# Batch 0's x1 transposed by the matrix engine, w_out's loads and scales set apart, x1's normalisation one step sooner

## Chip, core and metric

The kernel runs on one core of a Trainium2 chip. The metric is device time in microseconds (us) of one launch; three runs of the kernel before have a median of 2111.44 us (2109.45 to 2113.09). The engines are called PE (matrix multiply; PEld is its weight load), DVE (vector), ACT (scalar and activation functions), POOL (general purpose) and SP (which here only issues transfers). Banks are the eight PSUM banks into which PE writes.

## What is computed

The input x is 4 images of 64 x 64 positions with 384 channels, float32. The reference, cut to what matters:

```python
x = x + conv(_ln_c(x), w1, b1, w2, b2)      # spectral block
t = x.reshape(4, 4096, 384)                 # "x1" in the kernel
t = t + ffn(_ln_t(t), in_weight, in_bias, out_weight)

def conv(x):   # real 2-D Fourier transform over the 64 x 64 positions
    xf = rfft2(x)
    # per frequency: two complex block-diagonal layers (8 blocks of 48), gelu between
    return irfft2(softshrink(layer2(gelu(layer1(xf))), 0.01))

def ffn(x):    # 384 -> 1536 -> 384
    return gelu(x @ in_weight.T + in_bias) @ out_weight.T
```

## The kernel before

**Work items.** The tokens are cut into 32 batches of 512 (8 an image; PER_IMG is 8), each of 4 tiles of 128 tokens (TPB is 4). Every piece of work is an item such as (HD, group, part); each engine walks the same list of items in the same order and does its own share of each, so the list fixes the order on every engine, and semaphores alone tie the engines together. An engine that waits holds up everything behind it in its own list, and SP's list is where all transfers stand.

**The part ahead of the main loop** (`prologue`) does image 0's spectral block alone, since nothing else can run yet: 8 loads and W transforms, then 8 steps over groups of frequencies. A step s holds the H transform of group s (HD, evacuated by ACT line 1012 and DVE line 836 into `gf`), a shuffle of `gf` into `l1in` by 8 transfers in two halves (SH, line 538), layer 1 of group s-1 (L1; ACT 1019 gives `o`), its split (LO, `l2in`, ACT 1025 or POOL 691 and then DVE 845), layer 2 of group s-2 (L2; ACT 1034, then DVE 863 gives `z`) and the inverse H transform of group s-3 (IH, PE line 1219, stored by line 554). Between these stand items for the weights: w_in is loaded in 4 pieces (WL, line 600), w_out in 4 pieces of 576 KB (WOL, line 604), DVE takes each piece's largest magnitude (MG 0 to 7, line 803, `quarter_max`), POOL takes the maximum over partitions (`gmax`, line 716), DVE makes the scales from it in ten small chained instructions (lines 821 to 831; both are one item, SC), POOL scales and splits w_out in 36 instructions (WO, lines 700 to 706) and PE transposes w_in (WT, line 1237).

**Batch 0's x1.** After the inverse W transform (IW) DVE adds the residual, takes statistics (line 889, 894; AG), POOL makes the factor (681 to 685), DVE normalises into `x3n` (NX, line 903), ACT rounds to float16 (`x3s` high, line 1084) and DVE subtracts for the low part (line 909; both XH), and SP transposes both halves by two transfers (XT, line 610) into `xT16`, which the first matmuls of the feed-forward part read (`mm_up`, line 1307).

**The main loop** runs 32 batches of 12 steps. A step is `mm_up` (nine matmuls of 512 columns into bank 0), then a slot for side work, then `mm_down` of two steps earlier (twelve matmuls, line 1319), then a second slot. ACT's gelu (line 1129) empties bank 0 and the next `mm_up` waits for it. In the slots of images 0 to 2 the spectral block of the next image is fitted by a planner (`slots`); the items for the next batch's x1 stand at fixed places (`fixed`): IW at steps 5 and 6, AG at the second slot of step 7, NX of step 8, XH at the first slot of step 9, XT at its second. At the first batch of an image all of these come one step later (`new`).

Of the kernel before, what the change touches and what calls it, by code (L numbers as in the profile page):

```python
# [53 lines left out]
WD, HD, L1, L2, IH, IW, WT = "W-DFT", "H-DFT", "L1", "L2", "inverse H", "inverse W", "weight transpose"  # L54
# [8 lines left out]
WL, WOL, MG, SC, WO, SW, SS = (  # L63
    "w_in load", "w_out load", "magnitude", "scales", "w_out split", "small magnitudes", "small scales")
PAIRED = (WD, IH, IW)
ON_PE = PAIRED + (HD, L1, L2, NHD, NL1, NL2, WT)
# [24 lines left out]
def prologue():  # L91
    out = [(XL, n, 0) for n in range(PBUF)]
    out += [(ST, 0, 0), (ST, 1, 0), (NM, 0, 0), (ST, 2, 0), (NM, 1, 0)]
    for n in range(PER_IMG):
# [11 lines left out]
        if n == PER_IMG - 1:  # L106
# [4 lines left out]
    extra = {1: [(WL, 0, 0), (WL, 1, 0)], 2: [(WL, 2, 0), (WL, 3, 0)], 3: [(WOL, 0, 0), (WOL, 1, 0)],  # L111
             4: [(WOL, 2, 0), (WOL, 3, 0)], 5: []}
    for i in range(8):
        extra[3 + i // 3] += [(MG, i, 0)]
    extra[5] += [(SC, 0, 0)]
# [25 lines left out]
    out += [(XH, 0, 0), (XT, 0, 0), (ST, n, 0), (NM, n, 0)]  # L141
# [7 lines left out]
def fixed(n):  # L149
# [5 lines left out]
    if nxt < NBATCH:  # L155
# [5 lines left out]
        out[7 + new, 1] = [(AG, nxt, 0)]  # L161
        out[8 + new, 1] = [(NX, nxt, 0)]
        out[9 + new, 0] = [(XH, nxt, 0)]
        out[9 + new, 1] = [(XT, nxt, 0)]
# [135 lines left out]
def metaformer(nc, x, w1, b1, w2, b2, w_in, b_in, w_out, dft, dft16, signs, ones, out):  # L300
# [6 lines left out]
    start = [i.kind for i in PRO].index(SC)  # L307
# [18 lines left out]
    with ExitStack() as ctx:  # L326
# [128 lines left out]
        xs_hi, xs_lo, xT_in = sem("xs_hi"), sem("xs_lo"), sem("xT_in")  # L455
        up_done, gelu_done, h_hi, h_lo, down_done, out_done = (sem(n) for n in (
# [22 lines left out]
        def _(sp):  # L479
# [126 lines left out]
            def transpose_x(n):  # L606

                for s, split in ((0, xs_hi), (1, xs_lo)):
                    sp.wait_ge(split, (n + 1) * TPB)
# [49 lines left out]
        def _(pool):  # L659
# [48 lines left out]
            def work(i):  # L708
# [22 lines left out]
        def _(dve):  # L731
# [197 lines left out]
            def work(i):  # L929
# [54 lines left out]
        def _(act):  # L984
# [253 lines left out]

# [170 lines left out]
```

## Time and profile before

| | before |
|---|---|
| median of three runs | 2111.44 us |
| the profiled execution: its time, its span | 2110.6 us, 2108.8 us |
| PE busy | 1998.4 us, 95% |
| DVE, ACT, POOL busy | 1187.8, 855.7, 166.7 us |
| first matmul of the feed-forward part | at 210.6 us |
| mean granted clock of PE | 0.981 |

The span runs from the first to the last instruction; the 1.8 us around it are not shown by the profile. The granted clock is a share of 2.4 GHz: 1.00 is the upper level and 0.50 the lower (1.2 GHz). Busy shares are averages: before 211 us PE works on image 0 alone and waits often, after it PE is full nearly everywhere.

### The profile page before, as it was taken

The page shows a single profiled execution, that of the slowest core. Times are in us where ns is not written, and L with a number is a line of the kernel's source. Part 1 is how long each engine was busy: PE and PEld are TensorE (multiplying, and loading weights), DVE is VectorE, ACT ScalarE, POOL GpSimd, SP SyncE. Part 2 cuts the span into 40 slices and gives each one's busy share as a digit, 9 for nine tenths or more (in the row PEclk, how much of TensorE's full clock was granted, in tenths as well). Part 3 has the DMA queues.
Part 4 walks back from the last instruction along what each step waited for, and adds up shares of the span by engine and source line. Part 5 has one row for each costly group of instructions (what it writes and reads, how often), then busy time and mean ns, then how long its engine had stood idle before and what let it go on. Part 6 is the DMA issues. An engine that isn't in the chain of part 4 may idle for free.

```text
span 2108.8 us, 34482 instructions
## 1 busy us (share of the span) xinstructions
PE 1998.4 (95%) x13732; PEld 1114.9 (53%) x13732; DVE 1187.8 (56%) x2370; ACT 855.7 (41%) x1417; POOL 166.7 (8%) x293
## 2 busy tenths in 40 slices
PE   3685999999999999999999999999999999999999
PEld 1564445555555446556555456555555545555554
DVE  7577675556556675455566555555445444545543
ACT  6566554444443444344455334344344222222221
POOL 2235120000000120000011000000000000000000
PEclk8798999999999999999999999999999999999999
DMA  8766363433334563243443344332333222222320
GB/s 270 207 192 182 123 202 98 121 97 95 100 100 114 165 181 85 91 128 110 112 140 121 105 120 124 87 94 84 104 98 91 61 60 61 60 60 60 72 64 31
DMA packets 236428, 235.66 MB, mean 112 GB/s; under 512 B 118232, under 2 KB 227946, under 8 KB 236268
## 3 DMA queue, kind: packets, MB, share of 16 engines
q1 hardware_dynamic: 234644, 233.43, 38.8%
q8 instruction: 109, 1.79, 0.4%
q14 instruction: 51, 0.42, 0.1%
q10 hardware_dynamic: 1624, 0.03, 0.0%
HBM read 106.79 MB, written 75.50 MB: 86 GB/s over the span
## 4 chain that ended last, share of the span: by engine, by line
PE 84%; DMA 4%; SPq 3%; DVE 3%; ACT 2%; issue 2%; POOL 1%; DVEq 0%; ACTq 0%; POOLq 0%
PE bank L1307 33%; PE bank L1319 33%; PE bank L1155 9%; PE bank L1219 4%; PE bank L1145 4%; DMA l1in<-gf 2%; SPq L538 2%; DMA region_in<-x3s 1%; SPq L610 1%; DVE stats L744 1%; ACT stage_x L990 1%; ACT x3s L1084 0%; SPq L528 0%; DVE y L793 0%; POOL rstd L671 0%
## 5 line engine op out<-in xcount | busy, mean ns | idle before, releaser
L1319 PE MATMUL bank<-wout_hi,region_out 128*128 128x384 f16 x3072 | 813.7, 327 | 1.8 <-DVE x L926 1.8
L1307 PE MATMUL bank<-region_in,win_hi 128*128 128x512 f16 x2304 | 688.4, 380 | 21.0 <-DMA region_in<-x3s 19.2
L1129 ACT ACTIVATE region_out<-bank,bin_sb,down 128x512 f32<-128x512 f32 x384 | 298.1, 776 | 763.1 <-PE bank L1307 761.8
L1319 PE MATMUL bank<-wout_lo,region_out 128*128 128x384 f16 x1536 | 500.9, 326 | 0.0
L1319 PEld LDWEIGHTS bank<-wout_hi,region_out 128*128 128x128 f16 x3072 | 300.2, 98 | 269.6 <-issue 73.0
L1307 PE MATMUL bank<-region_in,win_lo 128*128 128x512 f16 x1152 | 438.0, 380 | 0.0
L917 DVE TENSOR_SCALAR region_out<-region_out,up 128x512 f16<-128x512 f32 x384 | 183.8, 479 | 297.9 <-ACT region_out L1129 297.8
L1307 PEld LDWEIGHTS bank<-region_in,win_hi 128*128 128x128 f16 x2304 | 217.2, 98 | 245.5 <-issue 30.0
L919 DVE SCALAR_TENSOR_TENSOR region_out<-region_out,up 128x512 f16<-128x512 f32 x384 | 288.5, 751 | 13.7
L1319 PEld LDWEIGHTS bank<-wout_lo,region_out 128*128 128x128 f16 x1536 | 150.6, 98 | 90.0 <-issue 0.3
L1307 PEld LDWEIGHTS bank<-region_in,win_lo 128*128 128x128 f16 x1152 | 112.8, 98 | 136.9 <-issue 1.4
L845 DVE SCALAR_TENSOR_TENSOR l2in<-o,sinv,l2in 96x512 f16<-96x512 f32 x128 | 97.8, 765 | 139.8 <-ACT l2in L1025 138.3
L836 DVE SCALAR_TENSOR_TENSOR gf<-bank,gf 96x512 f16<-96x512 f32 x128 | 87.4, 684 | 113.0 <-ACT gf L1012 112.8
L884 DVE TENSOR_TENSOR x<-bank,x 128x384 f32<-128x384 f32 x128 | 65.4, 552 | 141.0 <-PE bank L1145 141.0
L1019 ACT ACTIVATE o<-bank,l_down 96x512 f32<-96x512 f32 x128 | 86.3, 679 | 101.4 <-PE bank L1155 89.2
L1155 PE MATMUL bank<-l1in,w 97*96 97x256 f16 x768 | 104.8, 276 | 19.6 <-DMA l1in<-gf 19.5
L681 POOL TENSOR_TENSOR vpe<-mv,row 128x4 f32<-128x4 f32 x32 | 6.8, 212 | 1456.6 <-DVE mv L894 1456.5
L1155 PEld LDWEIGHTS bank<-mats,cols 128*96 128x96 f16 x1584 | 107.5, 127 | 24.7 <-issue 10.3
L863 DVE SCALAR_TENSOR_TENSOR z<-bank,lam,relu 128x384 f32<-128x384 f32 x128 | 77.9, 613 | 75.1 <-ACT relu L1034 75.0
L1012 ACT ACTIVATE gf<-bank 96x512 f16<-96x512 f32 x128 | 75.2, 589 | 99.3 <-PE bank L1155 84.6
L1155 PE MATMUL bank<-mats,cols 128*96 128x128 f16 x1584 | 113.2, 224 | 2.3 <-DMA cols<-spectrum_w 2.2
L1034 ACT ACTIVATE relu<-bank,lam 128x384 f32<-128x384 f32 x128 | 72.9, 578 | 96.0 <-PE bank L1155 95.4
(92 smaller groups left out, 1537.0 us busy)
## 6 DMA issues: line engine op xcount, KB each, us to landing
x<-x_dram SPq DMA_DIRECT2D x34, 768.0 KB, 4.8
spectrum_w<-y SPq DMA_DIRECT2D x32, 768.0 KB, 5.3
cols<-spectrum_w SPq DMA_DIRECT2D x64, 384.0 KB, 4.5
l1in<-gf SPq DMA_DIRECT2D x256, 96.0 KB, 2.6
inverse_h<-y SPq DMA_DIRECT2D x62, 384.0 KB
region_in<-inverse_h SPq DMA_DIRECT2D x62, 384.0 KB
out_dram<-x SPq DMA_DIRECT2D x31, 768.0 KB, 3.6
stage_x<-x_dram SPq DMA_DIRECT2D x29, 768.0 KB, 5.8
```

The costliest lines, as they stand in the source:

```text
L836: dve.scalar_tensor_tensor(lo, bk[0:PAIR, :].rearrange("p (r f) -> p r f", r=2), G_SCALE, hi, ALU.mult, ALU.subtract).then_inc(g_evac, 1)
L845: dve.scalar_tensor_tensor(lo, o1[0:PAIR, q % 2].rearrange("p (n f) -> p n f", n=2), sinv[0:PAIR, 0:1], hi, ALU.mult, ALU.subtract).then_i ...
L863: dve.scalar_tensor_tensor(z[:, m, hb * 4 * PAIR:(hb + 1) * 4 * PAIR], bk[:, 0:4 * PAIR], lam[:, 0:1], relu[:, q % 2], ALU.add, ALU.min).t ...
L917: dve.tensor_scalar(h16[i][:, 0], h32[i], up[:, 2:3], None, ALU.mult).then_inc(h_hi, 1)
L919: dve.scalar_tensor_tensor(h16[i][:, 1], h32[i], up[:, 2:3], h16[i][:, 0], ALU.mult, ALU.subtract).then_inc(h_lo, 1)
L1019: act.activation(o1[0:PAIR, q % 2], bk[0:PAIR, :], ACT.Gelu, scale=l1_down[0:PAIR, :]).then_inc(l1_act, 1)
L1129: act.activation(h32[m % HBUF], bank[0][:, 0:NT], ACT.Gelu, bias=bin_sb[:, m:m + 1], scale=down[:, 0:1]).then_inc(gelu_done, 1)
L1145: pe.matmul(banks[h2][to, 0:C], mat[rows, rows], src(th, h2)[rows], start=True, stop=True, tile_position=(h2 * HT, th * HT)).then_inc(done, 1)
L1155: mm = pe.matmul(dst, a[:, sa], b[:, sb], start=i == 0, stop=i == 2)
L1219: mm = pe.matmul(banks[du][:, 0:C].rearrange("p (n c) -> p n c", n=NB), mat[rows, r], z4[rows, r], start=r == 0, stop=last, tile_position= ...
L1307: mm = pe.matmul(bank[0][:, 0:NT].rearrange("p (t n) -> p t n", t=TPB), w[:, k, hid], xa[:, s, :, k], start=(i == 0), stop=(i == last))
L1319: mm = pe.matmul(bank[2 + t][:, 0:C], h16[m % HBUF][:, s, t * P:(t + 1) * P], w[:, m], start=(m == 0 and part == 0), stop=(m == MT - 1 and ...
```

## The change

1. **Loads and magnitudes.** In steps 3 and 4 the two pieces of w_out no longer stand ahead of the step's shuffle: the second piece of each step now lies between the shuffle's halves, and some magnitudes come earlier.
2. **Scales.** The maximum over partitions stays where it was, as an item GM on POOL alone; DVE's ten scale instructions (SC) move from step 5 to the beginning of step 6.
3. **Batch 0's transpose.** XH and XT of batch 0 go. For each of 4 tiles PE makes three 128 x 128 transposes of the normalised float32 values into a bank (item XP), ACT copies the bank as float16 into `xT16`, DVE subtracts for the low part, and `mm_up` waits for DVE. SP's two transfers and all that stood behind them on SP lose this wait.
4. **Main loop.** AG, NX, XH and XT move one step earlier in every batch; IW stays.

```diff
@@ prologue
-    extra = {1: [(WL, 0, 0), (WL, 1, 0)], 2: [(WL, 2, 0), (WL, 3, 0)], 3: [(WOL, 0, 0), (WOL, 1, 0)],
-             4: [(WOL, 2, 0), (WOL, 3, 0)], 5: []}
-    for i in range(8):
-        extra[3 + i // 3] += [(MG, i, 0)]
-    extra[5] += [(SC, 0, 0)]
+    extra = {1: [(WL, 0, 0), (WL, 1, 0)], 2: [(WL, 2, 0), (WL, 3, 0)],
+             3: [(WOL, 0, 0), (MG, 0, 0), (MG, 1, 0), (WOL, 1, 0), (MG, 2, 0)],
+             4: [(WOL, 2, 0), (MG, 3, 0), (MG, 4, 0), (WOL, 3, 0), (MG, 5, 0)],
+             5: [(MG, 6, 0), (MG, 7, 0), (GM, 0, 0)], 6: [(SC, 0, 0)]}
...
-    out += [(XH, 0, 0), (XT, 0, 0), (ST, n, 0), (NM, n, 0)]
+    out += [(XP, 0, t) for t in range(TPB)] + [(ST, n, 0), (NM, n, 0)]
@@ fixed
-        out[7 + new, 1] = [(AG, nxt, 0)]
-        out[8 + new, 1] = [(NX, nxt, 0)]
-        out[9 + new, 0] = [(XH, nxt, 0)]
-        out[9 + new, 1] = [(XT, nxt, 0)]
+        out[6 + new, 1] = [(AG, nxt, 0)]
+        out[7 + new, 1] = [(NX, nxt, 0)]
+        out[8 + new, 0] = [(XH, nxt, 0)]
+        out[8 + new, 1] = [(XT, nxt, 0)]
@@ POOL
-                if i.kind == SC:
+                if i.kind == GM:
                     pool.wait_ge(amax_ready, 3)
@@ DVE
+            def first_x1_low(t, bk):
+                hi, lo = (xT16[0][:, i, t].rearrange("p k n -> p (k n)") for i in range(2))
+                dve.wait_ge(xp_hi, t + 1)
+                dve.tensor_tensor(lo, bk[:, 0:C], hi, ALU.subtract).then_inc(xp_lo, 1)
@@ ACT
+            def first_x1_high(t, bk):
+                act.wait_ge(xp_done, t + 1)
+                act.activation(xT16[0][:, 0, t].rearrange("p k n -> p (k n)"), bk[:, 0:C], ACT.Copy).then_inc(xp_hi, 1)
@@ PE
+            def first_x1_transpose(t, bk):
+                pe.wait_ge(t_norm, t + 1)
+                for k in range(KT):
+                    mm = pe.transpose(bk[:, k * P:(k + 1) * P], x3n[:, t, k * P:(k + 1) * P], ident)
+                mm.then_inc(xp_done, 1)
...
             def mm_up(n, m):
                 c = n * MT + m
-                if m == 0:
-                    pe.wait_ge(xT_in, (n + 1) * 2 * DMA)
+                if n == 0 and m == 0:
+                    pe.wait_ge(xp_lo, TPB)
+                elif m == 0:
+                    pe.wait_ge(xT_in, n * 2 * DMA)
```

SP's list at step 4 of the part ahead of the main loop, before (a row is a line of the kernel, what is written and from what; the shuffle is `l1in<-gf`, eight transfers in one row):

```order
38 L528 DMA cols<-spectrum_w 64x4x768 x2
39 L554 DMA inverse_h<-y 128x2x384
40 L604 DMA region_out<-w_out_dram 128x3x384
41 L554 DMA inverse_h<-y 128x2x384
42 L604 DMA region_out<-w_out_dram 128x3x384
43 L538 DMA l1in<-gf 48x2x512 x8
```

The same place now:

```order
39 L529 DMA cols<-spectrum_w 64x4x768 x2
40 L555 DMA inverse_h<-y 128x2x384
41 L605 DMA region_out<-w_out_dram 128x3x384
42 L555 DMA inverse_h<-y 128x2x384
43 L539 DMA l1in<-gf 48x2x512 x4
44 L605 DMA region_out<-w_out_dram 128x3x384
45 L539 DMA l1in<-gf 48x2x512 x4
```

One piece of w_out has moved from ahead of the shuffle's first half to behind it.

DVE's list at steps 5 and 6, before: the last magnitude, then the scales in the middle of layer 2's `z`:

```order
97 L803 TENSOR_REDUCE quarter_max<-region_out 128x1
98 L808 TENSOR_REDUCE amax<-quarter_max 128x1 x2
99 L808 TENSOR_REDUCE amax<-bin_sb 128x1
100 L836 SCALAR_TENSOR_TENSOR gf<-bank,gf 96x2x256
101 L845 SCALAR_TENSOR_TENSOR l2in<-o,sinv,l2in 96x512
102 L863 SCALAR_TENSOR_TENSOR z<-bank,lam,relu 128x384
103 L821 SCALAR_TENSOR_TENSOR bound<-gmax 128x1
...
112 L831 TENSOR_SCALAR down<-down,pow 128x1
113 L845 SCALAR_TENSOR_TENSOR l2in<-o,sinv,l2in 96x512
114 L863 SCALAR_TENSOR_TENSOR z<-bank,lam,relu 128x384
115 L836 SCALAR_TENSOR_TENSOR gf<-bank,gf 96x2x256
```

And now:

```order
102 L864 SCALAR_TENSOR_TENSOR z<-bank,lam,relu 128x384
103 L846 SCALAR_TENSOR_TENSOR l2in<-o,sinv,l2in 96x512
104 L864 SCALAR_TENSOR_TENSOR z<-bank,lam,relu 128x384
105 L837 SCALAR_TENSOR_TENSOR gf<-bank,gf 96x2x256
106 L846 SCALAR_TENSOR_TENSOR l2in<-o,sinv,l2in 96x512
107 L822 SCALAR_TENSOR_TENSOR bound<-gmax 128x1
...
116 L832 TENSOR_SCALAR down<-down,pow 128x1
117 L837 SCALAR_TENSOR_TENSOR gf<-bank,gf 96x2x256
```

The ten scale instructions stand four instructions later; the second `z` no longer waits behind them.

SP's list where batch 21's x1 is transposed (line 610), before:

```order
283 L554 DMA inverse_h<-y 128x2x384 x2
284 L538 DMA l1in<-gf 48x2x512 x4
285 L610 DMA_TRANSPOSE region_in<-x3s 128x12x128 x2
286 L538 DMA l1in<-gf 48x2x512 x4
287 L586 DMA region_in<-inverse_h 64x1536 x2
```

And now:

```order
287 L555 DMA inverse_h<-y 128x2x384 x2
288 L611 DMA_TRANSPOSE region_in<-x3s 128x12x128 x2
289 L539 DMA l1in<-gf 48x2x512 x8
290 L587 DMA region_in<-inverse_h 64x1536 x2
291 L616 DMA out_dram<-x 128x4x384
```

The transposes stand ahead of both halves of that shuffle, where they stood between them.

## Rows read from the trace of the kernel before

**Rows 1.** The page: span, and PE's busy time with its share of the span.

```profile
span 2108.8 us, 34482 instructions
PE 1998.4 (95%) x13732; PEld 1114.9 (53%) x13732; DVE 1187.8 (56%) x2370; ACT 855.7 (41%) x1417; POOL 166.7 (8%) x293
```

**Rows 2.** PE's waits, whole run: waited for, us in total, times, longest.

```profile
PE bank L1307 <- DMA region_in<-x3s: 19.2, 4, 14.4
...
PE bank L1319 <- DVE x L926: 1.8, 1, 1.8
```

**Rows 3.** Chain that ended last, from 112 us: start, us, what.

```profile
119.49 1.01 SPq L604
...
123.71 6.42 DMA l1in<-gf
...
141.20 0.17 DVE bound L821
...
143.19 0.65 DVE l2in L845
```

**Rows 4.** PE in time, 122 to 149 us: start, duration, what, [idle before, releaser].

```profile
123.69 0.87 PE L1155 MATMUL bank<-mats,cols 128*96 128x128 f16 x12
124.50 1.56 PE L1219 MATMUL bank<-z,mats 64*128 64x384 f32 x8
...
130.26 1.48 PE L1155 MATMUL bank<-l1in,w 97*96 97x256 f16 x12 [2.38 <-DMA l1in<-gf]
...
138.55 1.83 PE L1219 MATMUL bank<-z,mats 64*128 64x384 f32 x8 [1.85 <-DVE z L863]
...
144.51 2.93 PE L1219 MATMUL bank<-z,mats 64*128 64x384 f32 x8 [2.69 <-DVE z L863]
147.37 1.51 PE L1155 MATMUL bank<-mats,cols 128*96 128x128 f16 x12
```

**Rows 5.** Stretches of 2 us: busy time of each engine, PE's granted clock, transfer share, GB/s.

```profile
124.00:126.00 2.00, 2.00 (x20) 1.12 (x17) 1.91 (x3) 0.92 (x2) 0.76 (x1) 1.00 1.05 388
140.00:142.00 2.00, 1.82 (x14) 1.30 (x12) 0.66 (x5) 0.00 (x0) 0.38 (x1) 0.50 0.00 0
```

**Rows 6.** POOL in time, 134 to 164 us.

```profile
140.79 0.38 POOL L716 PARTITION_ALL_REDUCE gmax<-amax  x1 [6.00 <-issue]
148.75 0.58 POOL L700 TENSOR_SCALAR region_out<-region_out,up 128x384 f32<-128x384 f32 x1 [7.58 <-issue]
...
157.01 1.04 POOL L691 TENSOR_TENSOR l2in<-o,sinv 96x512 f16<-96x512 f32 x1 [2.02 <-ACT o L1019]
...
162.52 1.04 POOL L691 TENSOR_TENSOR l2in<-o,sinv 96x512 f16<-96x512 f32 x1 [2.55 <-ACT o L1019]
```

**Rows 7.** All engines in time, 187 to 216 us: batch 0's x1.

```profile
187.04 1.53 PE L1237 MATMUL bank<-mats,stage_x 128*128 128x128 f32 x12
...
201.38 1.65 DVE L903 TENSOR_SCALAR region_out<-x,mv,rstd 128x384 f32<-128x384 f32 x4 [1.74 <-POOL rstd L685]
201.90 1.76 ACT L1084 ACTIVATE x3s<-region_out 128x384 f16<-128x384 f32 x4 [11.90 <-DVE region_out L903]
...
204.82 1.93 DVE L744 BATCH_NORM_STATS2 stats<-stage_x 128x6 f32<-128x384 f32 x4
...
209.13 2.50 ACT L990 ACTIVATE stage_x<-stage_x,shift,rstd 128x384 f32<-128x384 f32 x4 [5.47 <-POOL shift L675]
...
210.60 1.01 PE L1307 MATMUL bank<-region_in,win_hi 128*128 128x512 f16 x2 [14.36 <-DMA region_in<-x3s]
...
214.70 0.78 ACT L1129 ACTIVATE region_out<-bank,bin_sb,down 128x512 f32<-128x512 f32 x1 [3.07 <-PE bank L1307]
...
215.53 0.60 PE L1307 MATMUL bank<-region_in,win_hi 128*128 128x512 f16 x2 [0.93 <-ACT region_out L1129]
```

**Rows 8.** The same view at batch 21: SP's transposes, PE behind a shuffle.

```profile
1539.83 3.54 SPq L610 DMA_TRANSPOSE region_in<-x3s  x2
...
1548.03 0.83 PE L1155 MATMUL bank<-l1in,w 97*96 97x256 f16 x6 [1.12 <-DMA l1in<-gf]
```

More of the change, by code:

```diff
@@ L52 @@
 EARLY_K = HALF - UG
-WD, HD, L1, L2, IH, IW, WT = "W-DFT", "H-DFT", "L1", "L2", "inverse H", "inverse W", "weight transpose"
+WD, HD, L1, L2, IH, IW, WT, XP = (
+    "W-DFT", "H-DFT", "L1", "L2", "inverse H", "inverse W", "weight transpose", "x1 transpose on TensorE")
 NHD, NL1, NL2 = "Nyquist H-DFT", "Nyquist L1", "Nyquist L2"
@@ L62 @@
     "x1 transpose")
-WL, WOL, MG, SC, WO, SW, SS = (
-    "w_in load", "w_out load", "magnitude", "scales", "w_out split", "small magnitudes", "small scales")
+WL, WOL, MG, GM, SC, WO, SW, SS = (
+    "w_in load", "w_out load", "magnitude", "largest magnitudes", "scales", "w_out split", "small magnitudes", "small scales")
 PAIRED = (WD, IH, IW)
-ON_PE = PAIRED + (HD, L1, L2, NHD, NL1, NL2, WT)
+ON_PE = PAIRED + (HD, L1, L2, NHD, NL1, NL2, WT, XP)
 Work = namedtuple("Work", "kind n part banks before")
@@ L306, in metaformer @@
     PRO, LEFT, AT = with_banks()
-    start = [i.kind for i in PRO].index(SC)
+    start = [i.kind for i in PRO].index(GM)
     ON_POOL = [(i.n, i.part) for at, i in enumerate(PRO)
@@ L455, in metaformer @@
         xs_hi, xs_lo, xT_in = sem("xs_hi"), sem("xs_lo"), sem("xT_in")
+        xp_done, xp_hi, xp_lo = sem("xp_done"), sem("xp_hi"), sem("xp_lo")
         up_done, gelu_done, h_hi, h_lo, down_done, out_done = (sem(n) for n in (
@@ L608, in transpose_x @@
                 for s, split in ((0, xs_hi), (1, xs_lo)):
-                    sp.wait_ge(split, (n + 1) * TPB)
+                    sp.wait_ge(split, n * TPB)
                     sp.dma_start_transpose(xT16[n % 2][:, s].rearrange("p t k n -> p (t k) n"),
@@ L899, in normalise_x1 @@
                     dve.wait_ge(wout_step, 3 * MT)
+                elif n == 1:
+                    dve.wait_ge(xp_done, TPB)
                 else:
-                    dve.wait_ge(xs_hi, n * TPB)
+                    dve.wait_ge(xs_hi, (n - 1) * TPB)
                 for t in range(TPB):
@@ L960, in work @@
                     x1_low(i.n)
+                if i.kind == XP:
+                    first_x1_low(i.part, bks[0])
                 if i.kind == SW:
@@ L1079, in x1_high @@
             def x1_high(n):
-                if n >= 1:
-                    act.wait_ge(xT_in, n * 2 * DMA)
+                if n >= 2:
+                    act.wait_ge(xT_in, (n - 1) * 2 * DMA)
                 for t in range(TPB):
@@ L1115, in work @@
                     x1_high(i.n)
+                if i.kind == XP:
+                    first_x1_high(i.part, bks[0])
             for i in PRO:
@@ L1259, in emptied @@
                     pe.wait_ge(win_lo_done, n + 1)
+                if kind == XP:
+                    pe.wait_ge(xp_lo, part + 1)
                 if kind == NHD:
@@ L1293, in work @@
                     weight_transpose(i.n, bks[0])
+                if i.kind == XP:
+                    first_x1_transpose(i.part, bks[0])
             def mm_up(n, m):
                 c = n * MT + m
-                if m == 0:
-                    pe.wait_ge(xT_in, (n + 1) * 2 * DMA)
+                if n == 0 and m == 0:
+                    pe.wait_ge(xp_lo, TPB)
+                elif m == 0:
+                    pe.wait_ge(xT_in, n * 2 * DMA)
                 if c >= 1:
```

2 lines of the change are left out of this document (1 added, 1 removed).

## The prediction

> **What bounds the kernel now.** I read the page first: PE is busy 95% of the span [rows 1], so what is not PE's own work must be looked for in the 110 us in which it idles, and most of these lie ahead of 211 us. Next the list of PE's waits: before the feed-forward matmuls of line 1307 it waited 19.2 us for the transposes of x1, in four places, one of 14.4 us [rows 2]. The reader is to see that the change's third and fourth parts have two different prices: 14.4 us at batch 0 and 19.2 - 14.4 = 4.8 us in the three others. Then the chain that ended last, which shows who was waited for ahead of the main loop: SP issues a piece of w_out, a shuffle lands 6.42 us behind its last issue, then DVE's ten scale instructions lie on the chain, which wait for `gmax` [rows 3]. PE in time shows what these cost: idle 2.38, 1.85 and 2.69 us, and afterwards the same matmuls take longer [rows 4]; the stretches give the clock for it, 1.00 at 124 us and 0.50 at 140 us [rows 5]. POOL and batch 0 in time come last [rows 6, 7].
>
> **Loads of w_out.** At step 4 SP spends 119.49 to 120.56 on the second piece, then issues the shuffle, whose first half lands at 130.13 (123.71 + 6.42) [rows 3]; PE has waited 2.38 us for it [rows 4]. The piece now stands behind that half. What the half saves is SP's slot, 1.07 us, and the passage of the bytes: 576 KB at the 388 GB/s of the full stretch [rows 5] is 1.5 us. Together 2.6 us. PE cannot start before its own earlier work is done, 2.38 us sooner at most; some of DVE's magnitudes also move into idle places, which lets PE come to this point a few tenths sooner. I take 2.6. Lower bound 1.1 us (SP's slot alone, if the shuffle's own small packets were what took the time), upper 2.9. The second half now has the piece ahead of it, but layer 1 takes it up only behind the first half's matmuls, and MG 7, which needs the piece, stands in step 5 directly ahead of the scales of 141.20 [rows 3]: hidden, unless the piece lands more than 10 us after its issue.
>
> **Scales.** Nothing is removed: ten instructions, 141.20 to 143.19, 2.0 us on DVE [rows 3]. But in step 5 DVE had given `z` at 138.5 (PE starts on it at 138.55 [rows 4]) and then stood still until `gmax`, 2.7 us; the second `z`, behind the scales, released PE at 144.51 after an idle 2.69 [rows 4]. Without them `z` comes about 4.7 us sooner, before PE has finished the H transform ahead of it, so all 2.69 us go. POOL's part was no wait for DVE: it idles 6.00 us ahead of `gmax` and 7.58 ahead of its first w_out instruction with no releaser [rows 6], which is its own changeover, and both stay. In step 6 the scales stand ahead of an evacuation of `gf`; what hides them there is DVE's idle time, 44% on average [rows 1], so I cost them at 0, and at 2.0 us if it is gone there, which would still leave 0.7 of the 2.7.
>
> **The clock.** PE runs the inverse H transform in 1.56 us and the H transform in 0.87 at the upper level, and took 1.83 at 138.55, 2.93 at 144.51 and 1.51 at 147.37 [rows 4, 5]. With another H transform between them, counted like the last, the slow ones cost 0.27 + 0.64 + 1.37 + 0.64 = 2.9 us. Ahead of the fall PE had idled 2.38 and 1.85 us within 9 us. The first goes; the wait of 1.85 stays, since MG 7 still stands ahead of `z`. I take it that the clock stays up. The other end is 0 gained.
> The Trainium skill, page TensorE: Matmul & The Clock Gate, section HAM oscillation — how this bites in real kernels, says that waits between bursts of matmuls drop PE to half its clock, each burst then beginning slow. The trace agrees at 140 us, where the clock reads 0.50. [...]
>
> **What caps this.** 2.6 + 2.7 + 2.9 = 8.2 us. But POOL's w_out split gains only the first 2.6, since its start follows `gmax` by 7.6 us whatever DVE does. POOL then idles 2.02 and 2.55 us before two of its `l2in` [rows 6]; these can go too. Its later `l2in`, which layer 2 needs, come 2.6 + 2.0 + 2.6 = 7.2 us sooner at most. So 7.2 us with the clock up, 5.3 without.
>
> **Batch 0's transposes.** Gone: ACT's and DVE's split, two transfers. Added: 12 transposes, 4 copies by ACT, 4 subtractions by DVE. Twelve transposes took 1.53 us with the clock up, at 187.04 [rows 7]; here PE has idled, so twice that, 3.1 us, paced by `x3n` from 201.8 on (a quarter of the 1.65 us behind 201.38): the last is done near 205.0. ACT's copy (0.44 each by its split of 1.76 for four, more from PSUM) and DVE's half microsecond bring the last low part to about 206.2, and the first matmul from 210.60 to 206.3 us: 4.3 us sooner.
> Little of it counts. DVE's statistics of the next x batch begin behind the last low part: at 204.82 before, at 206.2 now, 1.4 us later. POOL and ACT's normalisation follow it (209.13 to 211.63 before, so to 213.0) and stand ahead of the first gelu in ACT's list. Before, gelu waited for PE until 214.70; now it waits for its own engine until 213.0. The second `mm_up` can start 1.7 us sooner, at 213.8. The first `mm_up` took 4.1 us (210.60 to 214.70), so PE stands idle from 210.4, some 3.4 us, and the second `mm_up` would run slow: pairs of its matmuls took 1.01 us at 210.60 and 0.60 at 215.53 [rows 7], 0.2 us a matmul, so nine cost 1.8 us more. 1.7 - 1.8 = -0.1. I take 0; bounds -0.5 and +1.7. SP's transfers that stood behind the two transposes start sooner and nobody waits for them.
> The same page, section Part 4: PE-mode transpose, says that transposes do not count as work that raises PE's clock. No run here shows it yet; by it the first `mm_up` would run slow as it did before.
>
> **Main loop.** 384 steps in 1898 us are 4.9 us a step. The three waits are 4.8 us together [rows 2], so none is longer than the step of lead that is given; 0.3 us are left to the next condition (bank 0). 4.5 us gained. Nothing is added, but the order changes. On SP the transposes (two issues, 3.54 us [rows 8]) pass shuffles. At batch 21 the half of a shuffle that stood behind them cost PE 1.12 us [rows 8]; by the new list one half stands directly behind them at batches 4, 17 and 21, and none at the old places: at worst 3 x 1.1 = 3.4 lost, at best 1.1 gained. I take -0.5. Main loop 4.0; bounds 1.1 and 5.9. On DVE and ACT the moved instructions are the same ones in the step before, beside about half an engine of other work: 0.
>
> **The sum**, against the profiled execution's own 2110.6 us: 7.2 + 0 + 4.0 = 11.2, so 2099.4; against the median of the three runs, 0.84 us more, 2100.2. I forecast 2100. A difference of about 0.2%, 4.2 us, is the least that the measurement can tell from no change.
>
> **Rivals.**
> The clock falls in step 5 after all: for it speaks the wait of 1.85 that stays, against it that 2.38 us of waiting no longer come ahead of it. Then 5.3 + 0 + 4.0 = 9.3, 2102.
> The shuffle is late anyway: its small packets, not w_out's bytes, fill the transfers between 126 and 130 us. Then the first term is about 0.5 and the wait of 2.38 stays; the clock falls as before; 0.5 + 2.7 + 0 + 4.0 = 7.2, 2104.
> Everything comes out at its best, the second `mm_up` included: 7.5 (the first term at 2.9) + 1.7 + 5.9 = 15.1, 2096.
> The part ahead of the main loop gives back its gain at a later wait (image 0's inverse store and load, which no part of the change touches, follow with it and should only shift), and the new order on SP costs the main loop 3.4: 11.2 - 7.2 - 2.9 = 1.1 gained, 2110: no change that can be told.
> Slower: DVE has no room for NX and XH where they stand now. The place is `split_h`, which stands behind them in DVE's list and for which `mm_down` waits. NX is 1.65 us [rows 7] and the low part about as much, in a step of 4.9 of which DVE is busy 56% on average [rows 1]; where they fall beside image work's own evacuations, PE would wait. 24 batches have such work. To be slower by 4.2 us it must cost 15.4 us, 0.64 us a batch; at 0.8 it is 19.2 lost: 2099.4 + 19.2 = 2118.6. Against it: PE waited for DVE at line 1319 once in the whole run, 1.8 us [rows 2].
>
> **Chances.** Forecast 0.47; clock falls 0.18; shuffle late 0.12; best 0.09; no change 0.09; slower 0.05. Faster: 0.47 + 0.18 + 0.12 + 0.09 = 0.86; same 0.09; slower 0.05. The range from 2095.5 to 2106 takes in the first four with their bounds and leaves out the last two.
>
> **What would show it.** Right: PE's wait at the shuffle of step 4 under 0.8 us; no wait at the second inverse H transform of step 5, and 1.56 us for it; `gmax` about 2.6 us sooner; the first matmul near 199 us, and after it an idle 3 us or more until ACT; three waits for x1's transposes gone, those of the shuffles about as large. Wrong: 2.9 us for that transform; the shuffle landing as late after SP's issue as before; the second `mm_up` directly behind the first; waits of `mm_down` for DVE in many batches.

## The result, and the profile after

The changed kernel takes 2102.24 us, the kernel before 2109.70 us (medians of 11 runs each): ratio 0.9963, 95% interval 0.995 to 0.9975, which is 5.3 to 10.5 us faster. A second, later set (6 and 11 runs) gave 2100.51 against 2109.72 us, ratio 0.9953 (0.9938 to 0.9968). The forecast was 2100 us, 11.2 us gained. In a set of 11 runs or more one kernel's times lie 8 to 15 us apart, so a pair of profiles can't be read as the difference of the medians: the two spans differ by 10.8 us.

The page and the list of PE's waits (waited for, us in total, times, longest) of the changed kernel:

```profile
span 2098.0 us, 34507 instructions
PE 2001.1 (95%) x13744; PEld 1118.3 (53%) x13744; DVE 1189.9 (57%) x2370; ACT 855.2 (41%) x1417; POOL 170.8 (8%) x293
```

```profile
PE bank L1171 <- DMA l1in<-gf: 19.5, 12, 3.3
...
PE bank L1258 <- DVE region_out L906: 5.8, 1, 5.8
...
PE bank L1335 <- ACT region_out L1145: 4.3, 3, 3.3
PE bank L1171 <- DMA nyq_l1in<-nyq_g: 3.9, 1, 3.9
PE bank L1235 <- DVE z L864: 3.7, 5, 1.8
...
PE bank L1161 <- DVE y L794: 1.4, 2, 0.8
...
PE bank L1335 <- DVE region_in L917: 1.3, 1, 1.3
```

The 19.2 us for x1's transposes [rows 2] are gone without rest. In their place stand 5.8 us ahead of the new transposes, 1.3 us behind them for DVE's low parts and 3.3 us for ACT. The wait for shuffles (`l1in`) is 19.5 us as before, and that for the small shuffle of the last frequency (`nyq_l1in`) is new in this size; it was 2.75 us. New too are two waits, 1.4 us together, until DVE has emptied banks of the W transform (`y`).

Step 4's shuffle, the chain of the changed kernel from 112 us (start, us, what), and PE in time behind it:

```profile
117.55 1.02 SPq L539
...
121.18 5.16 DMA l1in<-gf
```

```profile
118.88 1.56 PE L1235 MATMUL bank<-z,mats 64*128 64x384 f32 x8 [0.26 <-DVE z L864]
...
126.48 1.67 PE L1171 MATMUL bank<-l1in,w 97*96 97x256 f16 x12 [1.93 <-DMA l1in<-gf]
127.94 1.49 PE L1171 MATMUL bank<-mats,cols 128*96 128x128 f16 x12
...
132.90 2.24 PE L1171 MATMUL bank<-l1in,w 97*96 97x256 f16 x12
135.07 1.56 PE L1235 MATMUL bank<-z,mats 64*128 64x384 f32 x8
...
137.36 1.56 PE L1235 MATMUL bank<-z,mats 64*128 64x384 f32 x8
```

Against [rows 3, 4]: the second w_out piece is gone from the chain, both waits for `z` in step 5 are gone, and both transforms take 1.56 us. The first of these two was not ended by the change: PE came to it later, 36.2 us behind the H transform at 98.84, where in the second set `z` released PE after 34.1 us. But PE still waited 1.93 us for the shuffle, and now the matmuls behind that wait ran slow (1.49 where 0.84 is usual): the clock fell at 127 us instead of 140. In the second set the same program had neither the wait nor the fall, and there the wait of 1.85 us ahead of step 5's first transform stayed, as forecast (PE in time):

```profile
135.64 1.56 PE L1235 MATMUL bank<-z,mats 64*128 64x384 f32 x8 [1.85 <-DVE z L864]
```

Stretches of 4 us (busy time of each engine, PE's granted clock, transfer share, GB/s), first set, then second:

```profile
128.00:132.00 4.00, 3.68 (x41) 3.50 (x40) 4.00 (x6) 3.99 (x8) 1.03 (x1) 0.50 1.05 367
```

```profile
128.00:132.00 4.00, 2.89 (x51) 2.74 (x50) 4.00 (x6) 3.35 (x7) 1.04 (x1) 1.00 1.07 294
```

Batch 0, all engines in time, of the changed kernel:

```profile
194.75 2.79 PE L1258 MATMUL bank<-mats,region_out 128*128 128x128 f32 x12 [5.76 <-DVE region_out L906]
195.66 2.41 ACT L1098 ACTIVATE region_in<-bank 128x384 f16<-128x384 f32 x4 [12.75 <-PE bank L1258]
...
198.58 1.93 DVE L745 BATCH_NORM_STATS2 stats<-stage_x 128x6 f32<-128x384 f32 x4
198.81 1.01 PE L1335 MATMUL bank<-region_in,win_hi 128*128 128x512 f16 x2 [1.26 <-DVE region_in L917]
...
202.88 2.50 ACT L1000 ACTIVATE stage_x<-stage_x,shift,rstd 128x384 f32<-128x384 f32 x4 [4.81 <-POOL shift L676]
...
205.29 0.76 ACT L1145 ACTIVATE region_out<-bank,bin_sb,down 128x512 f32<-128x512 f32 x1
...
206.10 1.03 PE L1335 MATMUL bank<-region_in,win_hi 128*128 128x512 f16 x2 [3.29 <-ACT region_out L1145]
```

The first matmul comes 11.8 us sooner than [rows 7], near 199 us as said. Then PE waits 3.29 us for the gelu, which stands behind the normalisation at 202.88 on ACT, and the second nine matmuls run slow (pairs of 1.03 us): the next in line, as forecast.

Batch 1, all engines in time, is where a wait stands that was not forecast:

```profile
306.58 1.96 DVE L912 TENSOR_TENSOR x3s<-region_out,x3s 128x384 f16<-128x384 f32 x4 [0.33 <-ACT x3s L1094]
...
308.46 0.68 DVE L837 SCALAR_TENSOR_TENSOR gf<-bank,gf 96x512 f16<-96x512 f32 x1
309.17 2.60 SPq L539 DMA_DIRECT2D l1in<-gf  x4
...
311.81 3.44 SPq L611 DMA_TRANSPOSE region_in<-x3s  x2
313.48 0.83 PE L1171 MATMUL bank<-l1in,w 97*96 97x256 f16 x6 [2.55 <-DMA l1in<-gf]
...
315.35 2.75 SPq L539 DMA_DIRECT2D l1in<-gf  x4
...
319.79 0.83 PE L1171 MATMUL bank<-l1in,w 97*96 97x256 f16 x6 [0.93 <-DMA l1in<-gf]
```

DVE's low parts of batch 2's x1 stand ahead of the `gf` that starts image 1's first shuffle, and SP's two transposes now stand between its halves.

### The profile page after: what moved, and what is told of

It is laid out like the page before. It is cut to its first block, busy times and chain, and to the rows that moved or that the text cites. A ratio compares the mean times of both kernels' runs of the same rounds, so it can differ in the third digit from the quotient of the medians.

```text
span 2098.0 us, 34507 instructions
## 1 busy us (share of the span) xinstructions
PE 2001.1 (95%) x13744; PEld 1118.3 (53%) x13744; DVE 1189.9 (57%) x2370; ACT 855.2 (41%) x1417; POOL 170.8 (8%) x293
## 4 chain that ended last, share of the span: by engine, by line
PE 85%; DMA 4%; DVE 4%; SPq 3%; ACT 2%; issue 2%; POOL 1%; DVEq 0%; ACTq 0%; POOLq 0%
PE bank L1347 34%; PE bank L1335 33%; PE bank L1171 10%; PE bank L1161 4%; PE bank L1235 4%; DMA l1in<-gf 2%; SPq L539 1%; DVE stats L745 1%; ACT stage_x L1000 1%; SPq L611 1%; DVE y L794 1%; DMA spectrum_w<-y 1%; POOL rstd L672 0%; DVE gf L837 0%; DMA stage_x<-x_dram 0%
## 5 line engine op out<-in xcount | busy, mean ns | idle before, releaser
L1171 PE MATMUL bank<-l1in,w 97*96 97x256 f16 x768 | 105.1, 277 | 19.6 <-DMA l1in<-gf 19.5
```

The costliest lines, as they stand in the source:

```text
L1171: mm = pe.matmul(dst, a[:, sa], b[:, sb], start=i == 0, stop=i == 2)
```

## The experiments

Two measures are used beside the times. The **stretch** is the time on PE from the H transform that follows the first inverse H transforms (at 100.28 in the kernel before) to the last transposes of w_in (187.04 [rows 7]): parts 1 and 2 act in it, and what differs by chance ahead of it is left out. For batch 0 it is the time from the inverse W transform (193.41 before) to the second transform of x's batch 9 (224.31 before). For batches 1 and 2 it is the time from their first gelu to that of the next batch. All are starts read from PE and ACT in time. The ratio is to the kernel before in the same set of runs; medians of different sets are not compared.

| kernel | median, ratio to before | stretch | wait at step 4's shuffle | batch 0 | batch 1 | batch 2 | x1 waits at batches 8, 16, 24 |
|---|---|---|---|---|---|---|---|
| before | 2109.70 | 86.76 | 2.38 | 30.90 | 60.24 | 70.54 | 4.8 |
| changed | 2102.24, 0.9963 | 81.10 | 1.93 | 30.41 | 62.88 | 72.96 | 0 |
| changed, second set | 2100.51, 0.9953 | 78.07 | 0 | 30.30 | 62.88 | 72.81 | 0 |
| part 1 alone | 2106.53, 0.9978 (0.9963 to 0.9992) | 83.60 | 1.15 | 30.85 | 60.25 | 70.50 | 4.8 |
| part 2 alone | 2108.79, 0.9989 (0.9976 to 1.0001) | 82.00 | 2.29 | 32.82 | 60.30 | 70.88 | 4.9 |
| part 3 alone | 2111.61, 1.0003 (0.9988 to 1.0017) | 87.50 | 2.11 | 30.35 | 60.29 | 71.73 | 5.0 |
| part 4 alone | 2107.87, 0.9996 (0.998 to 1.0011) | 86.61 | 2.22 | 30.88 | 64.95 | 71.97 | 0 |
| without part 3 | 2100.77, 0.9952 (0.9935 to 0.997) | 81.35 | 0 | 30.09 | 63.04 | 71.13 | 0 |
| batch 2 set back | 2098.00, 0.9946 (0.9928 to 0.9965) | 81.38 | 3.00 | 30.18 | 60.24 | 72.69 | 0 |
| three batches only | 2099.41, 0.9952 (0.9933 to 0.997) | 78.94 | 0 | 30.29 | 60.27 | 73.02 | 0 |
| gelu first | 2097.43, 0.9935 (0.9914 to 0.9956) | 80.89 | 1.24 | 28.26 | 62.98 | 73.23 | 0 |
| piece sooner | 2100.17, 0.9953 (0.9936 to 0.9971) | 80.09 | 0 | 30.19 | 63.31 | 73.34 | 0 |
| three edits | 2093.96, 0.9926 (0.9908 to 0.9943) | 77.67 | 0 | 26.44 | 60.24 | 72.89 | 0 |
| three edits, fillers | 2086.32, 0.989 (0.9873 to 0.9907) | 77.76 | 0 | 24.68 | 60.24 | 72.02 | 0 |

**Part 1 alone**, in the kernel before (the scales stay where they were):

```diff
-    extra = {1: [(WL, 0, 0), (WL, 1, 0)], 2: [(WL, 2, 0), (WL, 3, 0)], 3: [(WOL, 0, 0), (WOL, 1, 0)],
-             4: [(WOL, 2, 0), (WOL, 3, 0)], 5: []}
-    for i in range(8):
-        extra[3 + i // 3] += [(MG, i, 0)]
-    extra[5] += [(SC, 0, 0)]
+    extra = {1: [(WL, 0, 0), (WL, 1, 0)], 2: [(WL, 2, 0), (WL, 3, 0)],
+             3: [(WOL, 0, 0), (MG, 0, 0), (MG, 1, 0), (WOL, 1, 0), (MG, 2, 0)],
+             4: [(WOL, 2, 0), (MG, 3, 0), (MG, 4, 0), (WOL, 3, 0), (MG, 5, 0)],
+             5: [(MG, 6, 0), (MG, 7, 0), (SC, 0, 0)]}
```

> The kernel before with only w_out's loads and DVE's magnitudes moved. Theory A (bytes and SP's slot): layer 1 of step 4 waits for its shuffle under 0.8 us, where it waited 2.38. Theory B (what the changed kernel's trace suggests): most of the gain comes earlier, from the magnitudes, which no longer hold up z in steps 3 and 4 (two waits of 1.01 and 1.07 us gone or small); the matrix engine comes to the shuffle earlier, so its wait there stays at 1.9 us or so, and the shuffle lands about 2.4 us sooner than before, or 3.8 if the matrix engine's clock in the step before also depends on the change. Both: the largest magnitude and all behind it 2.4 to 3.8 us sooner, first feed-forward matmul near 207.5 us. Rival: the two waits behind the scales (1.85 and 2.69) grow by the same amount, and nothing is left at the end of step 5.

The stretch is 3.2 us shorter. PE in time:

```profile
109.67 1.56 PE L1219 MATMUL bank<-z,mats 64*128 64x384 f32 x8
...
120.59 1.56 PE L1219 MATMUL bank<-z,mats 64*128 64x384 f32 x8 [0.26 <-DVE z L863]
...
127.42 1.48 PE L1155 MATMUL bank<-l1in,w 97*96 97x256 f16 x12 [1.15 <-DMA l1in<-gf]
...
141.72 2.93 PE L1219 MATMUL bank<-z,mats 64*128 64x384 f32 x8 [3.66 <-DVE z L863]
```

Theory B is right about where most of the gain comes from: two waits for `z` that the kernel before had at 110.47 and 122.20 (1.01 and 1.07 us) are 0 and 0.26, which is 1.8 of the 3.2 us, and 1.2 come from the shuffle, whose wait of 1.15 lies between the theories' under 0.8 and 1.9. The rival is refuted for the sum: the wait behind the scales grew from 2.69 to 3.66, but the one ahead of it fell from 1.85 to 1.34, and the gain arrives.

**Part 2 alone**, in the kernel before (POOL takes the maximum in the item GM, as in the change):

```diff
-             4: [(WOL, 2, 0), (WOL, 3, 0)], 5: []}
+             4: [(WOL, 2, 0), (WOL, 3, 0)], 5: [], 6: [(SC, 0, 0)]}
...
-    extra[5] += [(SC, 0, 0)]
+    extra[5] += [(GM, 0, 0)]
```

> The kernel before with only the ten scale instructions moved from step 5 to step 6. Theory: the wait of 2.69 us at the second inverse H transform of step 5 is gone, and that transform takes 1.56 us instead of 2.93 if the clock stays up, 2.93 if it falls as before; first feed-forward matmul 2.7 (clock falls) to 5.3 us sooner (clock up), near 208 or 205.3. Rival: the gain is given back at the side of the general purpose engine, whose split of w_out starts 7.6 us behind the largest magnitude as before and whose parts of layer 2's input then come late: under 1 us left at 193 us.

The stretch is 4.8 us shorter, so the rival falls. PE in time:

```profile
129.52 2.76 PE L1155 MATMUL bank<-l1in,w 97*96 97x256 f16 x12 [2.29 <-DMA l1in<-gf]
...
140.10 1.56 PE L1219 MATMUL bank<-z,mats 64*128 64x384 f32 x8
...
156.84 1.18 PE L1155 MATMUL bank<-w,l2in 97*128 97x96 f16 x24 [0.55 <-DVE l2in L845]
```

The transform at 140.10 waits for nothing and takes 1.56 us; the clock fell at step 4 in this profile. A new wait of 0.55 us stands at layer 2's input, 1.2 us in all with a wait for `z` behind it that grew from 0.22 to 0.85; this small part of the rival is real. The batch 0 column shows 1.9 us given back, because the second nine matmuls ran at the lower clock. That belongs to the execution, as far as the profiles show: without part 3 the second nine ran at the upper level in the four other profiles (pairs of 0.60 or 0.61), one of which has part 2 as well.

**Part 3 alone**: of the kernel before only these lines and the functions that they call are changed.

```diff
-    out += [(XH, 0, 0), (XT, 0, 0), (ST, n, 0), (NM, n, 0)]
+    out += [(XP, 0, t) for t in range(TPB)] + [(ST, n, 0), (NM, n, 0)]
```

> The kernel before with only batch 0's x1 transposed by the matrix engine. Theory (ACT next in line): the first feed-forward matmul starts 4.3 us sooner, near 206.3, but the first gelu waits for ACT's normalisation of x's batch 9 and comes 1.7 to 2.2 us sooner, near 212.7; the second nine matmuls then run at the lower clock, and the second transform of x's batch 9 (224.31 before) is 0 to 0.7 us sooner. Kernel within 1 us of before. Rival: the gap that opens costs nothing, and all 4.3 us arrive at the end (ratio 0.998).

PE and ACT in time:

```profile
203.65 1.01 PE L1336 MATMUL bank<-region_in,win_hi 128*128 128x512 f16 x2 [1.26 <-DVE region_in L918]
...
207.72 2.50 ACT L1001 ACTIVATE stage_x<-stage_x,shift,rstd 128x384 f32<-128x384 f32 x4 [4.81 <-POOL shift L677]
...
210.94 1.03 PE L1336 MATMUL bank<-region_in,win_hi 128*128 128x512 f16 x2 [3.29 <-ACT region_out L1146]
```

The theory holds: 4.8 us sooner at the first matmul (12.4 us behind the inverse W transform, 17.2 before), 0.55 us at the second transform of batch 9, and no gain in the time. **Without part 3** the same line is undone in the changed kernel:

```diff
-    out += [(XP, 0, t) for t in range(TPB)] + [(ST, n, 0), (NM, n, 0)]
+    out += [(XH, 0, 0), (XT, 0, 0), (ST, n, 0), (NM, n, 0)]
```

> The changed kernel without its third part: batch 0's x1 goes through ACT's and DVE's split and SP's two transposes as before. Theory (the third part's gain is given back): the first feed-forward matmul comes 4.5 us later against the inverse W transform than in the changed kernel, the second transform of x's batch 9 0.5 us later, the wait for the small shuffle of batch 2 is 2.7 to 3.1 us instead of 3.8 to 4.4, and the time is within 1 us of the changed kernel's, or up to 1.5 us faster. Rival: the third part is worth its 2 to 4 us at the end, and this kernel is that much slower.

2100.77 against 2100.51 us for the whole change in the same set: no sign of the rival's 2 to 4 us, though six runs each leave some 3 us either way. The trace speaks against it too: batch 0 takes 30.09 us without part 3 and 30.41 and 30.30 with it. Two expectations missed: the first matmul came 3.7 us later against the inverse W transform, not 4.5, and the second transform of batch 9 not 0.5 us later but 0.2 to 0.3 sooner. Batch 2 shows where part 3 may lose time: it is 71.7 to 73.3 us in the nine profiles with part 3 and 70.5 to 72.0 in the five without. The wait for the small shuffle there is 3.2 to 4.4 us with it and 2.7 to 3.4 without (3.37 here, where 2.7 to 3.1 was expected). A part of this arises on SP: the last of the shuffle's four issues stands 14.8 us behind the start of batch 2 in all five and 15.1 to 15.8 in all nine. No row shows why issues 140 us later should care; this stays open.

**Part 4 alone**, in the kernel before:

```diff
-        out[7 + new, 1] = [(AG, nxt, 0)]
+        out[6 + new, 1] = [(AG, nxt, 0)]
...
-        out[9 + new, 1] = [(XT, nxt, 0)]
+        out[8 + new, 1] = [(XT, nxt, 0)]
```

> The kernel before with only the main loop's x1 items one step earlier. Theory (two prices): the three waits for x1's transposes at batches 8, 16 and 24 (4.8 us) are gone, and in exchange the first shuffles of image 1's block, in batch 1, are late, because DVE's normalisation and low parts of the next x1 and the two transposes now stand ahead of the evacuation and of the second half: about 2.4 us back. Net 2 to 3 us faster (ratio 0.9986 to 0.999). Rival 1: the lead moves the waits to the next condition and gains under 1 us. Rival 2: the moved DVE work costs in most batches; then the matmuls of the down projection wait for DVE in many places and the kernel is slower than before by 4 us or more.

The three waits are gone, and batch 1 pays more than forecast, 4.7 us, part of it the lower clock (PE in time; the same six matmuls took 0.83 in the changed kernel):

```profile
320.61 1.49 PE L1155 MATMUL bank<-l1in,w 97*96 97x256 f16 x6 [2.61 <-DMA l1in<-gf]
```

The time, 0.8 us faster with an interval of 4.2 faster to 2.3 slower, doesn't tell the theory from rival 1; the trace speaks for the theory. Rival 2 is refuted: PE waited for DVE ahead of the down projection in one place, as before. **Batch 2 set back** in the changed kernel tests the collision:

```diff
+        late = new or nxt == 2
-        out[6 + new, 1] = [(AG, nxt, 0)]
+        out[6 + late, 1] = [(AG, nxt, 0)]
...
-        out[8 + new, 1] = [(XT, nxt, 0)]
+        out[8 + late, 1] = [(XT, nxt, 0)]
```

> The changed kernel, with the x1 items of batch 2 alone (they run in batch 1) one step later again, where they stood before. Theory (collision): the shuffle waits of batch 1, 2.55 and 0.93 us in the changed kernel, become 1.0 and 0 again, no wait for x1's transposes comes back, and the kernel is about 2.4 us faster than the changed one. Rival: these waits belong to the time at which batch 1 begins (9.4 us sooner), not to the order; then they stay as in the changed kernel, and the time too.

SP and PE in time:

```profile
306.83 8.32 SPq L540 DMA_DIRECT2D l1in<-gf  x8
...
311.13 0.83 PE L1172 MATMUL bank<-l1in,w 97*96 97x256 f16 x6 [0.73 <-DMA l1in<-gf]
...
316.89 0.83 PE L1172 MATMUL bank<-l1in,w 97*96 97x256 f16 x6 [0.38 <-DMA l1in<-gf]
```

The collision is shown: the two halves are together again, the waits are 0.73 and 0.38, batch 1 is 60.24 us, and no wait for x1 came back. The ratio to the kernel before is 0.9946, against 0.9963 and 0.9953 of the changed kernel; the intervals overlap, so it is the trace that shows the cause. **Three batches only**, in the changed kernel:

```diff
-        out[6 + new, 1] = [(AG, nxt, 0)]
+        out[7, 1] = [(AG, nxt, 0)]
...
-        out[8 + new, 1] = [(XT, nxt, 0)]
+        out[9, 1] = [(XT, nxt, 0)]
```

> The changed kernel, with the x1 items one step earlier only at the three first batches of an image (8, 16, 24), where the kernel before waited for them, and where they stood before at all others. Theory: the other 28 batches had no wait to lose, so the three waits stay gone (4.8 us) and the order of transfers of before comes back: shuffle waits of the main loop near 12 us in all, with 1.0 in batch 1; time within 1 us of the kernel with only batch 2 set back, or faster. Rival: the earlier place also helps shuffles elsewhere (2.25 at batch 16 became 0.37): then it is 2 to 3 us slower than with batch 2 alone set back.

The three waits stay gone and batch 1 is right; the waits for shuffles elsewhere come back in part (in batch 17 2.40 us, against 0.37 and 1.57 in the two profiles of the changed kernel). 2099.41 against 2098.00 us: theory and rival aren't told apart.

**Gelu first**: the normalisation of batch 9 goes from the end of the part ahead of the main loop into the first slot.

```diff
-    out += [(XP, 0, t) for t in range(TPB)] + [(ST, n, 0), (NM, n, 0)]
+    out += [(XP, 0, t) for t in range(TPB)] + [(ST, n, 0)]
...
-    for item in prologue():
+    first = (NM, PER_IMG + 1, 0)
+    at[0, 0, 0] += [first]
+    for item in prologue() + [first]:
```

> The changed kernel, with ACT's normalisation of x's batch 9 behind the first gelu instead of ahead of it. Theory (ACT next in line): the first gelu follows its matmuls at once, near 202.9 instead of 205.3; the second nine matmuls start near 203.7 instead of 206.1, the third gelu comes up to 3.5 us sooner (216.15 in the changed kernel), and the kernel gains 2 to 3.5 us on the changed one. Rival: the transform of x's batch 9, which needs that normalisation, or the statistics of batches 10 and 11 on DVE and POOL, are next; then the first gelu is sooner but the third is where it was, and the time is within 1 us of the changed kernel's.

ACT and PE in time:

```profile
205.10 0.78 ACT L1147 ACTIVATE region_out<-bank,bin_sb,down 128x512 f32<-128x512 f32 x1 [4.83 <-PE bank L1337]
205.77 2.49 ACT L1002 ACTIVATE stage_x<-stage_x,shift,rstd 128x384 f32<-128x384 f32 x4
...
205.93 1.03 PE L1337 MATMUL bank<-region_in,win_hi 128*128 128x512 f16 x2 [0.93 <-ACT region_out L1147]
```

Gelu now follows PE, the wait behind it is 0.93, and batch 0 is 2.15 us shorter, though the second nine matmuls still ran slow. So part 3's gain was there and stood behind ACT's list. With all three edits, below, they ran at the upper level, and batch 0 is another 1.82 us shorter.

**Piece sooner**: the third piece of w_out beside the second.

```diff
-                out += [spare[k]]
+                out += [spare[k]] * (spare[k] != (WOL, 2, 0)) + [(WOL, 2, 0)] * (spare[k] == (WOL, 1, 0))
```

> The changed kernel, with the third piece of w_out loaded a step earlier, beside the second; the order of every other engine is the same. So no byte of w_out stands ahead of the first half of step 4's shuffle. Theory (bytes): that half lands about 3.7 us behind its last issue instead of 5.16, layer 1's wait falls from 1.93 to about 0.4, and the matmuls behind it run at the upper clock, which gives up to 3 us more; the largest magnitude 1.5 to 4 us sooner. Rival 1: other transfers or the shuffle's own small packets fill the time: landing and wait stay within 0.3 us. Rival 2: the wait goes, but the clock falls anyway: 1.5 us.

PE did not wait for the shuffle at all, in this and the two kernels below that have the edit (PE in time):

```profile
124.00 1.48 PE L1171 MATMUL bank<-l1in,w 97*96 97x256 f16 x12
```

The wait was 0 in three of the seven profiles that have part 1 without this edit, too (1.15 to 3.00 in the others), so three of three could be chance. Counted from the start of the stretch, though, the first half is issued from 17.2 us on in all three (18.4 to 19.3 in the seven) and has landed at 23.7 to 25.4 (25.7 to 29.1). So the edit brings the half sooner. The theory's own measure, the landing behind the last issue, is 2.91, 4.86 and 3.23 us against 3.3 to 7.0: how much is due to the bytes and how much to SP's slot stays open. Its ratio, 0.9953, is that of the changed kernel. **Three edits** (batch 2 set back, gelu first, piece sooner), and the same **with fillers**:

```diff
             def first_x1_transpose(t, bk):
+                for _ in range(14 * (t == 0)):
+                    pe.matmul(bk[:, :], h_fwd[:, 0], mats16[:, 0:2].rearrange("p a b c -> p (a b c)"), start=True, stop=True)
```

> The changed kernel with three edits together: batch 2's x1 items one step later, ACT's normalisation of x's batch 9 behind the first gelu, the third piece of w_out a step earlier. If the three causes are separate, the gains add: 2.4 + 2 + 1.5 to 3 us, so 6 to 7.5 us faster than the changed kernel, ratio 0.992 to 0.9935 against the kernel before. If one wait takes over from the other (the general purpose engine's split of w_out, which is late by the same changeover in all of them), it is within 2 us of the best single edit.

> The kernel with these three edits, and 14 matmuls of 512 columns with constant operands, whose result nobody reads, in the gap of the matrix engine ahead of batch 0's transposes. If an idle matrix engine is what lets the clock fall there, the first nine feed-forward matmuls run at the upper level, 2.0 us instead of 4.1, and the second nine too: 2 to 3.5 us faster at the second transform of x's batch 9 than without the fillers. Rival: the transposes that follow, in pieces with waits between them, let the clock fall again before the first nine matmuls; then nothing is gained, or up to 1 us is lost to the fillers.

> The changed kernel as it is, once more, to see which of its waits come back and which differ from one execution to the next. If the shuffle waits of batch 1 (2.55 and 0.93 us), the 3.3 us ahead of the second nine matmuls and the wait of 3.9 us for the small shuffle of the last frequency in batch 2 belong to the order, they come back within 0.3 us. If the wait of 1.93 us at step 4's shuffle and the stretches at the lower clock belong to the execution, they come back at other places or with other lengths.

The three edits add up: 2093.96 us, 6.6 us below the changed kernel in the same set, inside the expected 6 to 7.5. The repeated changed kernel gave 2.56, 0.91, 3.40 and 3.75 us for the waits that belong to the order, and neither the wait at step 4's shuffle nor a fall of the clock in the stretch: those belong to the execution. The fillers bring 2086.32 us, the best here, ratio 0.989. PE in time:

```profile
183.85 3.64 PE L1260 MATMUL bank<-mats 128*128 128x512 f16 x14
189.56 1.78 PE L1263 MATMUL bank<-mats,region_out 128*128 128x128 f32 x12 [2.08 <-DVE region_out L909]
192.77 0.59 PE L1340 MATMUL bank<-region_in,win_hi 128*128 128x512 f16 x2 [1.42 <-DVE region_in L920]
...
195.80 0.60 PE L1340 MATMUL bank<-region_in,win_hi 128*128 128x512 f16 x2 [0.93 <-ACT region_out L1148]
```

The first pair took 0.59 us instead of 1.01: the clock was up before batch 0's matmuls and stayed up through the waits of 2.08 and 1.42 us. By the Trainium skill, page TensorE: Matmul & The Clock Gate, section Part 4: PE-mode transpose, transposes don't count as work for the clock; the changed kernel agrees (right behind twelve of them a pair took 1.01), though PE had also idled 5.76 us ahead of them; with other matmuls ahead of the twelve it took 0.59. Batch 0 is 1.76 us shorter by the fillers, below the expected 2 to 3.5, as the second nine ran at the upper level without them too. The rest of the 7.6 us between the two kernels isn't explained: of the profiled pair, 2.0 us stand ahead of the fillers, where the two programs are alike, and 4.1 behind batch 0, where two profiles of one order (batch 2 set back, three edits) lie 3.7 us apart as well.

## Why the prediction was right, and where its steps were not

By the two ratios 7.8 and 9.9 us were gained of the 11.2 forecast, inside the range. These gains lie nearer to two of the rivals, the late shuffle (7.2) and the falling clock (9.3), and the traces fit that: in part of the executions the shuffle was late or the clock fell, in others neither. That the times came so close to 2100 us is in part luck, since the kernel before measured 1.7 us less than the 2111.44 from which the forecast was taken. Step by step:

- **Loads of w_out** (2.6 forecast): 3.2 alone. "Some of DVE's magnitudes also move into idle places, which lets PE come to this point a few tenths sooner" is the step that failed: they ended two waits for `z`, worth 1.8 us, which were in the trace and which I had not listed. The first is gone in all seven profiles with part 1 and the third piece in its place; the second came back with 0.81 to 1.39 us in those three in which the first half of step 3's shuffle landed last (12.5 to 13.1 us behind the start of the stretch, 9.9 to 11.7 in the four others). The landing is worth less than thought and varies: behind its last issue the half took 6.2 to 7.1 us in the four profiles with the piece ahead of it (6.42, 6.18, 6.19, 7.07) and 3.3 to 7.0 in the seven with it behind (median 4.3). "Under 0.8 us" of waiting came true in three of seven, and in two of these three PE came about 1 us late itself, held by that second `z`.
- **Scales** (2.7): the wait went and stayed away; alone, with the clock, 4.8 us. The scales in step 6 were costed at 0; the waits there grew by 1.2 us.
- **The clock** (2.9, taken as gained): it isn't yes or no. Of the six profiles with parts 1 and 2 and no other edit in the stretch, two ran it without a fall (78.07, 78.94 us) and four with one (80.89 to 81.38): the means lie 2.7 us apart, near the 2.9 of the sum, but not by the clock alone, since three of the four also waited 1.24 to 3.00 us at the shuffle. The step went wrong in naming one place: it fell between 127 and 138 us, in two of the four again at 175 to 177, or not at all, and in one of them it was low at the start of the stretch as well. In all fourteen profiles it fell nine times between 127 and 141 us, each time in a wait of PE of 1.85 to 3.66 us or shortly behind it. But the wait of 1.85 us in step 5 stands in eight of the profiles, and only in five did a fall follow it. The Trainium skill (page TensorE: Matmul & The Clock Gate, section HAM oscillation — how this bites in real kernels) describes such falls behind waits for transfers that are longer than this one; here a fall followed the shorter wait in five of eight, and the measurement decides. The same page of the Trainium skill, Part 1: The HAM clock gate (the "warmup" mystery), says that the place of the clock's rise behind a kernel's first matmuls differs from run to run; here the places of its falls do.
- **The cap** (7.2 with the clock up): it didn't hold. The stretch gains 8.7 and 7.8 us in the profiles without a fall, and 5.4 to 5.9 in the others; the mean of the six is 6.5. The forecast 7.2 is near that mean because two errors met: the clock fell in four of six, and the cap lay higher than thought. The reason for the latter is the first item: counted from the start of the stretch, `gmax` came at 40.51 us before (140.79 - 100.28), and at 38.00 (136.84 - 98.84) and 36.16 (137.72 - 101.56) in the two profiles of the change, so 2.5 and 4.4 us sooner, not 2.6 at most. The first matmul "near 199 us" came true at 198.81 with 1.4 us of luck: by so much this execution was ahead at the start of the stretch.
- **Batch 0** (0, with bounds -0.5 and 1.7): 0.5. ACT's normalisation, the idle 3.3 us and the slow second nine are all there; undoing the part changed nothing, and taking the normalisation out of the way brought the gain out.
- **Main loop** (4.0): from the second transform of batch 9 to the end of the span it is 1884.5 us before, 1881.4 and 1880.2 in the two profiles of the change, so 3.1 and 4.3. The size is right, its parts are not, so that is luck. The waits for x1 brought 5.4 us (batches 7, 15 and 23 went from 56.80, 56.19 and 50.91 to 56.24, 53.78 and 48.53), not 4.5. Of the listed collisions (batches 4, 17 and 21) one came, 0.80 us behind the transposes of batch 4, and the old wait of 1.12 us at batch 21 is 0.78; so far the -0.5 was fair. But the list missed batch 1, 2.6 us, and "on DVE and ACT ... 0" missed what stands behind the low parts there: `gf` in batch 1, and `y` in batches 0 and 8 (0.81 and 0.64 us of waiting). Batch 2 is 2.3 to 2.4 us longer besides, and batches 10 and 17 together 4.0 and 3.4 us shorter, which was in no term either. The slower rival named the right engine and the wrong victim: not `split_h`, but `gf` and `y`, in three batches and not in 24.

## What to carry to other kernels

When work moves one step earlier for all batches, find the batches that waited first: here three of 32 did, and one that didn't paid half of the gain back. Before an early start is costed, follow the next engine's list, as the first gelu was held by a normalisation that could wait; reordering that was worth more than the transposes alone. A wait in one profile need not be there in the next: two profiles of one program showed 1.93 us and nothing at the same place.

## What the runs showed of the hardware

With another way of transposing batch 0's x1, 140 us before, SP issued the last part of a small shuffle 0.3 to 1.0 us later in all nine profiles than in the five without it, and PE waited about a microsecond longer for it; I can't say how. The same wait of 1.85 us was followed by a fall of the clock in five profiles and by none in three. And here an idle matrix engine ahead of a large stage was worth filling: 14 matmuls into a bank that is overwritten anyway kept the clock at its upper level through the gaps that follow, 0.59 against 1.01 us a pair.
